# Issuing the second chunk's x load behind a short ScalarE copy

**Profiler page.** How to read it: one execution, slowest core, us unless ns; L and a number is a source line. 1 busy time by engine, 2 the same in 40 slices (tenths; PEclk the granted TensorE clock), 3 DMA queues, 4 the chain that set the end, 5 groups by cost and what they waited for, 6 DMA issues and landing times.

```text
span 706.0 us, 7725 instructions
## 1 busy us (share of the span) xinstructions
PE 701.3 (99%) x3087; PEld 577.7 (82%) x3087; DVE 610.7 (87%) x316; ACT 281.5 (40%) x178; POOL 0.2 (0%) x4
## 2 busy tenths in 40 slices
PE   9999999999999999999999999999999999999998
PEld 5888888888888888888888888888888888888886
DVE  7999999988888888888988889888898888888851
ACT  4444444334433343344334433443334334433431
POOL 0000000000000000000000000000000000000000
PEclk9999999999999999999999999999999999999999
DMA  9920202020020200202002010020100211000003
GB/s 350 364 91 30 91 29 68 23 89 30 30 89 0 89 30 30 89 0 89 30 30 89 19 70 30 30 89 30 59 30 30 89 30 59 30 30 0 1 1 119
DMA packets 11816, 44.16 MB, mean 63 GB/s; under 512 B 1440, under 2 KB 1696, under 8 KB 9888
## 3 DMA queue, kind: packets, MB, share of 16 engines
q1 hardware_dynamic: 10800, 42.34, 17.0%
q10 hardware_dynamic: 1008, 1.70, 0.7%
HBM read 41.94 MB, written 2.10 MB: 62 GB/s over the span
## 4 chain that ended last, share of the span: by engine, by line
PE 99%; DMA 1%; ACT 0%; SPq 0%; issue 0%
PE acc L417 96%; PE acc L503 2%; DMA w_raw<-w_first 1%; ACT x_rot L287 0%; SPq L150 0%
## 5 line engine op out<-in xcount | busy, mean ns | idle before, releaser
L228 ACT CAST zh<-z 128x2048 fp32r<-128x2048 f32 x120 | 230.0, 1916 | 381.6 <-PE acc L417 348.7
L307 DVE TENSOR_TENSOR zl<-z,zh 128x2048 fp32r<-128x2048 f32 x120 | 274.8, 2290 | 72.5 <-ACT zh L228 72.5
L299 DVE TENSOR_TENSOR z<-x_rot 128x2048 f32<-128x2048 f32 x120 | 274.2, 2285 | 0.0
L417 PE MATMUL acc<-zh,wh 128*128 128x512 f32 x996 | 267.1, 389 | 0.0
L417 PE MATMUL acc<-zh,wl 128*128 128x512 f32 x996 | 266.7, 389 | 0.0
L417 PE MATMUL acc<-zl,wh 128*128 128x512 f32 x996 | 247.5, 389 | 0.0
L417 PEld LDWEIGHTS acc<-zh,wh 128*128 128x128 f32 x996 | 186.8, 188 | 39.3 <-issue 0.4
L417 PEld LDWEIGHTS acc<-zh,wl 128*128 128x128 f32 x996 | 187.1, 188 | 38.8
L417 PEld LDWEIGHTS acc<-zl,wh 128*128 128x128 f32 x996 | 187.0, 188 | 38.8
L334 DVE TENSOR_TENSOR wl<-w_raw,wh 128x1024 fp32r<-128x1024 f32 (+1 forms) x34 | 39.3, 1156 | 0.0
L219 ACT CAST wh<-w_raw 128x1024 fp32r<-128x1024 f32 (+1 forms) x34 | 33.9, 996 | 2.4 <-DMA w_raw<-w_first 2.4
(11 more groups left out here) (9 smaller groups left out, 11.9 us busy)
## 6 DMA issues: line engine op xcount, KB each, us to landing
x_rot<-x_rows SPq DMA_DIRECT2D x15, 1024.0 KB, 4.8
w_raw<-w_pieces SPq DMA_DIRECT2D x30, 512.0 KB, 3.3
x_rot<-x_halves SPq DMA_DIRECT2D x13, 512.0 KB, 11.9
x_rot<-x_quarters SPq DMA_DIRECT2D x8, 256.0 KB, 5.1
w_raw<-w_first SPq DMA_DIRECT2D x4, 256.0 KB, 5.7
out_t<-x_rot ACTq DMA_DIRECT2D x4, 256.0 KB, 2.5
out_t<-x_rot SPq DMA_DIRECT2D x3, 256.0 KB, 2.5
x_rot<-x_quarters ACTq DMA_DIRECT2D x2, 256.0 KB, 4.0
```

What stands on the lines that cost most here:

```text
L228: nc.scalar.copy(zh[:, j % RING, :], z[:, j % RING, :]).then_inc(zh_ready, 1)
L299: nc.vector.tensor_tensor(z[:, j % RING, :], x0_rot[:, slot, :], x_rot[:, j, :], ALU.mult).then_inc(z_ready, 1)
L307: nc.vector.tensor_tensor(zl[:, j % RING, :], z[:, j % RING, :], zh[:, j % RING, :].bitcast(f32), ALU.subtract).then_inc(zl_ready, 1)
L417: return nc.tensor.matmul(acc[:, h, cols(n)], wj, zz[:, j % RING, cols(n)], start=start, stop=stop)
```

**Timings so far.**

| what | us |
|---|---|
| median of 3 runs (lowest, highest) | 708.15 (708.07, 708.35) |
| profiled execution, its own time | 707.83 |
| its span | 706.0 |
| TensorE matmuls busy | 701.3 (99%) |
| VectorE busy | 610.7 (87%) |
| ScalarE busy | 281.5 (40%) |
| SyncE's queue of DMA packets (q1) | 17.0% of the 16 DMA engines' span |

**Computes.**

```python
# x0: (2048, 128), x: (2048, 128), W: (256, 128, 128), b: (256,), all float32
outer = x0[:, :, None] * x[:, None, :]
out = jnp.einsum('bfp,ofp->bo', outer, W) + b
y = out[:, :, None]
```

**Patch.** ScalarE issues the x of unit 0, then makes a copy of one element per partition, from a constant into a tile that nothing reads, waits until this copy has signalled, and only then issues the x of unit 1. Its first weight rounding follows as before.

```diff
+    scrap = nc.alloc_sbuf_tensor("scrap", [P, 1], f32)
...
+    scalar_started = nc.alloc_semaphore("scalar_started")
...
-            for u in range(PAIR):
-                load_unit(act, x_rot[:, u, 0:NB], x_quarters, x_halves, u)
+            load_unit(act, x_rot[:, 0, 0:NB], x_quarters, x_halves, 0)
+            nc.scalar.copy(scrap[:], ones[:, 0:1]).then_inc(scalar_started, 1)
+            act.wait_ge(scalar_started, 1)
+            load_unit(act, x_rot[:, 1, 0:NB], x_quarters, x_halves, 1)
             round_pair(0)
```

**Estimate beforehand.** TensorE was taken as the bound at the start, with no lost time made up. Its third unit 0.65 us later, a little of that at half worth, gave about +0.5 us: 708.7 us, between 708.1 and 710.2.

**Outcome.** About level: a run takes 0.3% more time than it did.

The changed kernel takes 710.39 us (median of 8 runs, 709.67 to 710.73); the kernel before takes 708.15 us (median of 8 runs, 708.01 to 708.39). The ratio is 1.003, with a 95% interval of 1.002 to 1.0039: slower by 2.24 us. The profiled execution took 709.89 us, 2.06 us more than the one of before; its span is 708.1 us.

A forecast was written before the change was run, and what follows sets the result against it.

The forecast's parts named there:

- TensorE's third unit follow unit 1's x by 2.94 us: At the start: TensorE's third unit starts 2.94 us after unit 1's x lands, so at 9.2 us, 0.65 us later.
- the 0.24 us before its weight load at 8.56 us: At TensorE's third unit before the change: taken as a wait of 0.24 us in the chain from unit 1's x.
- the time of the issue: On ScalarE's queue: second issue moves from near 1.19 us to 2.7 us, behind table load and copy, 1.5 us later.
- the landing, the mis-sized term: Unit 1's x: 3.6 us from issue to landing, so landed at 6.3 us, 0.7 us later.
- less crowded: Unit 1's load, issued later: reason to lower its time to land from 4.0 us to an estimated 3.6 us.
- the sum: Whole kernel: third unit 0.65 us later, a little of the delay worth half, about +0.5 us in all.
- the delay at half price: TensorE's first matmuls: a little of the delay falls at the low clock, where lost time is worth half.
- the way to over 0.2%: Gaps between TensorE's first units keep the clock low some 3 us longer, half lost: about 710.3 us; slower 18%.
- the shape: TensorE bounds the start; nothing behind makes up lost time, with 681.02 us of matmuls following without a break.
- the earlier first weights: At the start: first weights land some 0.4 us sooner than 5.35 us, but TensorE must wait for its third unit anyway.

**Why the kernel is slower, and where the prediction went wrong.**

**The main cause.** ScalarE's wait for the copy's signal sends out the second chunk's x at 2.69 us instead of about 1.19 us, and there the load takes 5.17 us to land instead of 4.4 us: 1.5 us of the delay come from the later issue, the rest from the longer landing. VectorE, which works in order, starts that product at 7.89 us instead of 5.62 us, 2.27 us later, and the kernel, whose TensorE works almost without a break to the end, can't make it up. With the copy left in place and only the wait taken away the issue went out at 1.24 us and the kernel took 708.16 us, against 708.17 us before the change; with copy and wait moved behind the issue it took 708.28 us. The cost follows the landing: in the profiled runs of three kernels that have the wait (with SyncE's later loads held to the same signal, the change alone, and with four matmuls put into TensorE's gap), VectorE started this product at 7.70, 7.89 and 7.99 us, and they took 709.69, 709.89 and 709.98 us.

**How 2.27 us become 2.06 us.** Units 0 and 1 are the products of the first 512 columns of the first two chunks, and unit 2, TensorE's third, is the next product. Lines of the timeline and of the chain before:

```profile
5.48 3.67 PE L417 MATMUL acc<-z,w_raw 128*128 128x512 f32 x8 [0.85 <-DMA w_raw<-w_first]
...
8.13 0.19 PEld L417 LDWEIGHTS acc<-z,w_raw 128*128 128x128 f32 x1 [0.24 <-issue]
...
9.22 0.42 PEld L417 LDWEIGHTS acc<-zh,wl 128*128 128x128 f32 x2
...
10.70 0.69 DVE L334 TENSOR_TENSOR wl<-w_raw,wh 128x512 fp32r<-128x512 f32 x1
...
11.50 0.41 PEld L417 LDWEIGHTS acc<-zh,wl 128*128 128x128 f32 x2
...
686.51 16.46 PE acc L503 x81
```

Before the change TensorE needed until 5.48 + 8 x 0.43 = 8.92 us for units 0 and 1, so the product of unit 2, rounded at 8.30 us, had 0.6 us to spare. The prediction let TensorE's third unit follow unit 1's x by 2.94 us, and took the 0.24 us before its weight load at 8.56 us for a wait; the weight load before it shows the same 0.24 us, so there was no wait to carry over. After the change TensorE does wait for this product, and its third unit follows VectorE's start on unit 1 by 10.49 - 7.89 = 2.60 us. The weight loads of unit 2's second pass (zh with wl) come at 10.83 us instead of 9.22 us, 1.61 us later. VectorE, busy without a break from 9 us on, stays 2.0 us late (its second weight split starts at 12.72 us instead of 10.70 us), and at 13.46 us TensorE runs into that and waits 0.36 us more: now it is 13.46 - 11.50 = 1.96 us late. At the end of the main line of matmuls it is 688.56 - 686.51 = 2.05 us, and the profiled executions differ by 2.06 us. The timed medians differ by 2.24 us; what the slower of those runs lose beyond this is not known.

**Right: the time of the issue.** The prediction placed the table load (1.28 us) and the copy ahead of the second issue and had it at 2.7 us; it went out at 2.69 us. The Trainium skill, "ScalarE: Activation LUTs", section "What ACT_TABLE_LOAD costs", gives about 1283 ns for the load and about 1380 ns more for a drain at every switch to a different set. The trace agrees on the load, 1283 ns, and shows no drain at this first load: the copy starts at 2.48 us, right behind it.

**Wrong: the landing, the mis-sized term.** The prediction took 4.0 us from issue to landing, lowered it to 3.6 us as "less crowded", and had the x at 6.3 us. It took 5.17 us. The 4.0 us were a median of two loads of 3.5 and 4.4 us, issued at 0.74 and 1.19 us, when the DMA engines were just starting. The trace of before shows what a load of the same size took that was issued later. The load that SyncE was issuing in 2.68 to 2.75 us (KB, us from issue to landing):

```profile
x_rot<-x_quarters SPq DMA_DIRECT2D x1, 256.0 KB, 5.0
```

With 5.0 us in the sum, the x lands at 7.7 us, 2.1 us late, and the sum is close to the measurement. That load stood behind others in SyncE's own queue, though, and ScalarE's did not, so that the two times agree is not shown to have one cause. "Less crowded" was the wrong way round: SyncE issues a load about every half microsecond from 1.66 us on, and in the trace of before its loads issued between 1.66 and 3.06 us took 4.6, 4.8, 5.0 and 5.2 us, each later one longer. With SyncE's loads held back until the x had landed, it took 2.93 us (one run); with them held back only to the same moment, 4.99 us. So some 2 us of its 5.17 us come from SyncE's loads issued beside and behind it. The packets show part of how. In the changed kernel, of the two queues in 4.5 to 5 us, 5 to 5.5 us and 5.5 to 6 us (packets, MB, share):

```profile
q1 hardware_dynamic: 99, 0.18, 101.4%
...
q1 hardware_dynamic: 77, 0.15, 92.8%
q10 hardware_dynamic: 14, 0.03, 15.5%
...
q10 hardware_dynamic: 45, 0.09, 56.2%
q1 hardware_dynamic: 48, 0.08, 45.3%
```

ScalarE's queue (q10) moves nothing between 4 and 5 us, so its first packets for this load come over 2.3 us after the issue, and then gets about half of the packets. Before the change it ran on without a break from its first load into its second; now it has run empty by 4 us, so the start-up of the second load shows. The Trainium skill, "DMA: Bandwidth & Descriptors", section "Queues, rings and completion order", says that each DMA engine serves the queues with work in turn, packet by packet; the 45 and 48 packets in 5.5 to 6 us agree. Why the first packets come 2.2 us and more after the issue when SyncE issues too, and after 1.3 to 1.8 us when it doesn't, these runs don't settle. Loads issued ahead are not the reason, since with SyncE held to 2.69 us only one packet moved before 5 us. Nor are busy engines the whole of it: in that kernel no packet of either queue moved from 4.6 to 4.7 us.

**Wrong: the delay at half price, and the way to over 0.2%.** The prediction had TensorE's first units run at the low clock, where lost time would count half, and its way to 710.3 us was a clock kept low for some 3 us longer by the gaps. Their matmuls do come 0.43 us apart, as at the low clock. The granted clock's reading of 1.00 doesn't decide it, since it stands over the warm-up too, whose first bf16 matmuls of 512 columns come 0.43 us apart, at 1.2 GHz. With four such bf16 matmuls put into the gap, they ran 0.21 us apart (2.4 GHz) between units that kept their 0.43 us, and the kernel took 710.58 us. So the clock had risen before the gap, each of the two instructions of an unsplit fp32 matmul of 512 columns takes 0.43 us at the upper level, and with the gap unfilled too unit 1 kept 0.43 us (4 in 1.98 us) and the passes after it 0.23 us. The time of that rival was close to the measured one by chance; its mechanism is not there, and no part of the delay counts half.

**Right: the shape.** TensorE, busy 99% of the span, did not take the late start back: 2.05 us of it were left at the end of the main line. And the earlier first weights (TensorE at 5.07 us instead of 5.48 us) were worth nothing, since it then waited for the next unit.

**What to carry to other kernels.**

When an issue moves to a later time, take its time to land from loads that the trace shows issued at that time, not from the median of the line. Here a load issued 1.5 us later landed some 2.3 us later: its packets began late and then shared the DMA engines with loads that the other queue issued beside and behind it. A copy ahead of a DMA issue on the same engine cost nothing here, and a wait for the copy's signal did: it puts the copy, and a table load ahead of it, between the issues.

**What the hardware showed that was not expected.**

- With no wait between them, ScalarE's queue issues a DMA during a table load that stands ahead of it in the program: at 1.24 us, with the table load at 1.18 to 2.46 us.
- A 256 KB load issued at 2.69 us landed after 2.93 us when the other queue issued nothing more until then, and after 4.99 to 5.27 us when it did. Its first packets moved before 4.5 us in the one case and near 5 us or later in the other, though in one kernel the engines were only 42% busy in 4.5 to 5 us.
- An unsplit fp32 matmul of 512 columns is recorded as two instructions 0.43 us apart, 0.86 us together, where a bf16 one takes 0.21 us and one of the rounded ones of the main line 0.23 us.
